# Cross-attention of a decoder: scores on half the contraction rows, values products in column pairs

### What is the reference?

```python
def _L1_xattn_ref(query, key, value, Wq, bq, Wk, bk, Wv, bv, Wo, bo):
    ...
    q = proj(query, Wq, bq)      # (B, 16, S, 16)
    k = proj(key, Wk, bk)        # (B, 16, 77, 16)
    v = proj(value, Wv, bv)
    attn = jnp.einsum('bhqd,bhkd->bhqk', q, k) / jnp.sqrt(jnp.float32(Dh))
    attn = jax.nn.softmax(attn, axis=-1)
    out = jnp.einsum('bhqk,bhkd->bhqd', attn, v)
    ...
    return jnp.einsum('bsd,ed->bse', out, Wo) + bo
```

### What does the change do?

The eight heads of a half are seen as two sets of four. The two score matmuls contract only the 64 rows of their own four heads: rows 0 to 63 for the first, rows 64 to 127 for the second. The 616 positions are cut anew: two chunks of 128 that belong to the first four heads, one of 104 that holds the last 52 positions of both sets, and two chunks of 128 of the second four heads. The four chunks that belong to one set are transposed and multiplied in pairs (first set, second set), each matmul writing only the 64 output rows of its set; the shared chunk writes all 128. The mask for the values matrix is made by four selects on GpSimd instead of two.

```diff
-LASTR = HC * LC - 4 * P
+H4 = HC // 2
+REST = H4 * LC - 2 * P
+CHUNK = (0, P, 2 * P, 2 * P + 2 * REST, 3 * P + 2 * REST)
+ROWS = (P, P, 2 * REST, P, P)
+PAIRED = (0, 3, 1, 4, 2)
...
                 for q in range(2):
-                    mm = pe.matmul(PS[:, 2 * (n % 2) + q, 0:4 * LC], qTx[g % 2][:, k, P * j:P * j + P],
-                                   Kbd[:, k, g // 2, 4 * q:4 * q + 4, :].rearrange("p h l -> p (h l)"), start=True, stop=True)
+                    rows = slice(64 * q, 64 * q + 64)
+                    mm = pe.matmul(PS[:, 2 * (n % 2) + q, 0:4 * LC], qTx[g % 2][rows, k, P * j:P * j + P],
+                                   Kbd[rows, k, g // 2, 4 * q:4 * q + 4, :].rearrange("p h l -> p (h l)"), start=True, stop=True)
...
-                for c in range(NC5):
-                    rows = LASTR if c == NC5 - 1 else P
-                    mm = pe.transpose(PS[0:rows, 4 + c // 4, P * (c % 4):P * (c % 4) + P], e[:, P * c:P * c + rows], ident)
+                for c, i in enumerate(PAIRED):
+                    mm = pe.transpose(PS[0:ROWS[i], 4 + c // 4, P * (c % 4):P * (c % 4) + P], e[:, CHUNK[i]:CHUNK[i] + ROWS[i]], ident)
...
                 for c in tiles:
-                    rows = LASTR if c == NC5 - 1 else P
-                    mm = pe.matmul(bank(b0 + k)[:, cols], Vx[0:rows, g // 2, k, c, :], PTx[g % 2][0:rows, NC5 * k + c, cols], start=(c == 0), stop=(c == NC5 - 1))
+                    i = PAIRED[c]
+                    if c < 4:
+                        cut = slice(64 * (c % 2), 64 * (c % 2) + 64)
+                        pe.matmul(PS[cut, b0 + k, cols], Vx[:, g // 2, k, i, cut], PTx[g % 2][:, NC5 * k + c, cols], start=(c < 2), stop=False)
+                    else:
+                        mm = pe.matmul(bank(b0 + k)[:, cols], Vx[0:2 * REST, g // 2, k, i], PTx[g % 2][0:2 * REST, NC5 * k + c, cols],
+                                       start=False, stop=True)
...
                     if m == 0:
-                        xa_values(g - 1, 0, range(0, 3))
+                        xa_values(g - 1, 0, range(0, 4))
                     if m == 1:
-                        xa_values(g - 1, 0, range(3, NC5))
-                        xa_values(g - 1, 1, range(0, 1))
+                        xa_values(g - 1, 0, range(4, NC5))
+                        xa_values(g - 1, 1, range(0, 2))
                     if m == 2:
-                        xa_values(g - 1, 1, range(1, NC5))
+                        xa_values(g - 1, 1, range(2, NC5))
```

More of the change, by code:

```diff
@@ L382, in _ @@
             pool.wait_ge(sem("l1_mask"), 4)
[L383 to L387, removed]
+            for n, (i0, i1) in enumerate(((0, 3), (3, NC5))):
+                pool.affine_select(out=vmask[:, i0:i1], in_=vmask[:, i0:i1], compare_op=ALU.is_ge, fill=0.0, base=CHUNK[i0],
+                                   pattern=[[P, i1 - i0], [-LC, HC]], channel_multiplier=1).then_inc(sem("l1_mask"), 1)
+                pool.wait_ge(sem("l1_mask"), 5 + 2 * n)
+                pool.affine_select(out=vmask[:, i0:i1], in_=vmask[:, i0:i1], compare_op=ALU.is_ge, fill=0.0, base=LC - 1 - CHUNK[i0],
+                                   pattern=[[-P, i1 - i0], [LC, HC]], channel_multiplier=-1).then_inc(sem("l1_mask"), 1)
             pool.wait_ge(sem("ffn_b_in"), 16)
@@ L619, in p_evac @@
                 act.activation(PTx[g % 2][:, NC5 * k:NC5 * k + 4, P * j:P * j + P], bank(4).rearrange("p (c n) -> p c n", c=4), ACT.Copy)
-                act.activation(PTx[g % 2][0:LASTR, NC5 * k + 4, P * j:P * j + P], bank(5)[0:LASTR, 0:P], ACT.Copy).then_inc(sem("xa_pT"), 1)
+                act.activation(PTx[g % 2][0:2 * REST, NC5 * k + 4, P * j:P * j + P], bank(5)[0:2 * REST, 0:P], ACT.Copy).then_inc(sem("xa_pT"), 1)
             def o_evac(g, k, half=None):
@@ L980, in _ @@
                     mem_norm(g - 1)
-            dve.wait_ge(sem("l1_mask"), 6)
+            dve.wait_ge(sem("l1_mask"), 8)
             for c in range(KD):
@@ L993, in _ @@
             for n, i in enumerate((4, 0, 1, 2, 3)):
-                rows = LASTR if i == NC5 - 1 else P
+                rows = ROWS[i]
                 dve.wait_ge(sem("l1_v_mm"), n + 1)
@@ L1570, in context_values @@
                         mm = pe.matmul(bank(V_BANK[i])[0:rows, D * b:D * b + D],
-                                       ctxR[:, b, k].rearrange("p h l -> p (h l)")[:, P * i:P * i + rows], WvT[:, k, :], start=(k == 0), stop=(k == KD - 1))
+                                       ctxR[:, b, k].rearrange("p h l -> p (h l)")[:, CHUNK[i]:CHUNK[i] + rows], WvT[:, k, :], start=(k == 0), stop=(k == KD - 1))
                 mm.then_inc(sem("l1_v_mm"), 1)
```

### What did one profiled run look like?

How to read it: one execution, slowest core, us unless ns; L and a number is a source line. 1 busy time by engine, 2 the same in 40 slices (tenths; PEclk the granted TensorE clock), 3 DMA queues, 4 the chain that set the end, 5 groups by cost and what they waited for, 6 DMA issues and landing times.

```text
span 878.3 us, 11330 instructions
## 1 busy us (share of the span) xinstructions
PE 764.4 (87%) x4105; PEld 446.5 (51%) x4105; DVE 543.4 (62%) x1120; ACT 553.1 (63%) x941; POOL 188.3 (21%) x214
## 2 busy tenths in 40 slices
PE   4974899999999989999699999679899979994397
PEld 2642122222222228988588888346556844441286
DVE  4899334342412118869821647878977567898886
ACT  3555799999999981423221341475777533598991
POOL 1678000000000002306000402384544200000002
PEclk9997899999999999999899999889999989998599
DMA  7200000000150220202053200002000000000002
GB/s 204 91 0 1 1 1 37 1 37 1 42 188 1 70 69 1 96 1 97 1 192 114 78 1 1 0 1 72 10 28 1 1 1 0 1 0 0 1 24 72
DMA packets 23582, 33.76 MB, mean 38 GB/s; under 512 B 3074, under 2 KB 20328, under 8 KB 23400
## 3 DMA queue, kind: packets, MB, share of 16 engines
q1 hardware_dynamic: 23384, 32.92, 11.3%
q10 hardware_dynamic: 144, 0.13, 0.1%
HBM read 28.59 MB, written 4.46 MB: 38 GB/s over the span
## 4 chain that ended last, share of the span: by engine, by line
PE 39%; ACT 31%; DVE 21%; issue 6%; POOL 1%; SPq 1%; DMA 1%; DVEq 0%; POOLq 0%; ACTq 0%
ACT arena L518 24%; PE banks L1812 5%; PE banks L1804 5%; PE banks L1605 5%; PE banks L1593 5%; PE banks L1705 3%; PE banks L1677 2%; DVE arena L893 2%; DVE arena L901 2%; DVE arena L1185 2%; PE banks L1502 2%; DVE arena L773 1%; ACT arena L695 1%; ACT arena L681 1%; PE banks L1625 1%
## 5 line engine op out<-in xcount | busy, mean ns | idle before, releaser
L518 ACT ACTIVATE arena<-banks 128x1024 f32<-128x1024 f32 x256 | 236.3, 1060 | 10.0 <-PE banks L1352 7.5
L1366 PE MATMUL banks<-arena 128*32 128x512 f32 x1024 | 138.1, 611 | 2.3 <-ACT arena L518 0.8
L342 POOL TENSOR_SCALAR arena<-arena 128x2 f32<-128x2 f32 (+1 forms) x38 | 10.0, 263 | 474.1 <-DVE arena L896 474.1
L1352 PE MATMUL banks<-arena 64*128 64x512 f16 x512 | 89.3, 389 | 11.9 <-ACT arena L518 8.0
L1804 PE MATMUL banks<-arena 128*128 128x512 f32 x192 | 85.9, 610 | 3.8 <-DVE arena L1196 3.7
L609 ACT ACTIVATE arena<-banks,arena 128x77 f32<-128x77 f32 x256 | 58.9, 363 | 22.1 <-DVE arena L1109 22.1
L1352 PEld LDWEIGHTS banks<-arena 64*128 64x128 f16 x512 | 22.9, 93 | 95.9 <-ACT arena L518 78.1
L1812 PE MATMUL banks<-arena 128*128 128x256 f32 x192 | 44.5, 397 | 26.6 <-ACT arena L716 26.6
L1804 PEld LDWEIGHTS banks<-arena 128*128 128x128 f32 x192 | 37.4, 196 | 51.7 <-issue 48.7
L1605 PE MATMUL banks<-arena 128*128 128x256 f32 x256 | 58.1, 389 | 5.8 <-DVEq L1031 5.8
L1605 PEld LDWEIGHTS banks<-arena 128*128 128x128 f32 x256 | 49.9, 196 | 13.1 <-issue 6.2
(11 more groups left out here) (221 smaller groups left out, 1407.4 us busy)
## 6 DMA issues: line engine op xcount, KB each, us to landing
arena<-in_L_ffn_w SPq DMA_DIRECT2D x16, 1024.0 KB, 7.4
w_kept<-arena SPq DMA_DIRECT2D x3, 768.0 KB, 3.3
arena<-w_kept SPq DMA_DIRECT2D x3, 768.0 KB, 5.1
arena<-in_x SPq DMA_DIRECT2D x4, 512.0 KB, 8.1
out_x<-arena SPq DMA_DIRECT2D x3, 512.0 KB, 2.9
arena<-in_L_ffn_b SPq DMA_DIRECT2D x1, 1024.0 KB, 9.0
arena<-in_L_ffn_w_gate SPq DMA_DIRECT2D x1, 768.0 KB, 7.4
arena<-in_L_ffn_w_up SPq DMA_DIRECT2D x1, 768.0 KB, 9.1
```

The source lines that it names most:

```text
L518: act.activation(PT[kt % 2][:, half], PS[:, 2 * (n % 3):2 * (n % 3) + 2, :], ACT.Exp, scale=DH ** -0.5 / QK_UP ** 2).then_inc(sem("exp_don ...
L1352: mm = pe.matmul(bank(2 * (n % 3) + h), KT[u % 2][64 * h:64 * h + 64, P * kt:P * kt + P], QT[u % 2][64 * h:64 * h + 64, 512 * half:512 * h ...
L1366: mm = pe.matmul(PS[32 * j:32 * j + 32, 6, :], VS[w][:, kt, h, :], PT[kt % 2][:, half, h, :], start=(kt == 0), stop=(kt == TB - 1))
```

### How long did it take before?

| what | before |
|---|---|
| median of 3 runs | 878.62 us (876.58 to 883.43) |
| profiled execution | 880.1 us, span 878.3 us |
| TensorE matmuls busy | 764.4 us, 87% of the span |
| VectorE busy | 543.4 us, 62% |
| ScalarE busy | 553.1 us, 63% |
| GpSimd busy | 188.3 us, 21% |
| score matmuls, line 1677 | 128 records, 43.1 us busy, 553.1 to 685.1 us |
| values matmuls, line 1705 | 100 records, 604.2 to 700.8 us |

### What was predicted before the run?

TensorE was taken to bound cross-attention from about 637 us, VectorE to set the pace before. Gains of 7.5, 3.5 and 2.5 us summed to 13.5, rounded to 12.5 for imperfect pairs: 866 us, range 860 to 873.

### Did it help?

Run time stayed within half a per cent, down by 0.29%.

| | before | after |
|---|---|---|
| median of 20 runs | 879.0 us (876.33 to 883.96) | 876.99 us (872.99 to 880.05) |
| ratio to before | | 0.9971, 95% interval 0.9959 to 0.9982 |
| span of the profiled execution | 878.3 us | 873.5 us |
| TensorE matmuls busy | 764.4 us | 752.3 us |
| score matmuls busy, same 128 records | 43.1 us | 30.1 us |

The kernel is 0.29% faster, about 2.5 us by the ratio, where 12.5 us were forecast. The two spans differ by more than that, but 3 us of their 4.8 lie before and behind cross-attention, where the change touches only the mask and the values matrix, and little of that; the stage itself is 1.6 us shorter in the profiles.

A forecast was written before the change was run, and what follows sets the result against it.

The forecast's parts named there:

- The forecast of 30 us: TensorE work removed in cross-attention: 16.6 us from score matmuls over 32 turns plus 13.8 us from values products, roughly 30 us.
- 0.52 us less a turn: Cross-attention scores: paired matmuls overlap, so a turn falls from 1.04 to about 0.52 us, 16.6 us over 32 turns.
- The values term: Cross-attention values products: five chunks cost as much as three, so two fifths of about 34.6 us go, 13.8 us.
- blocks of self-attention: Evidence for overlap: four 64-row matmul records of 512 columns in 0.61 us; eight 32-row-writing records in 1.07, serially 3.46 us.
- imperfect pairs: Allowance on the whole sum: 13.5 us less, rounded to 12.5 us in case pairs overlap imperfectly.
- its way to a slower kernel: 64-row fp32 pairs don't overlap while TensorE's new gaps lower its clock, ending near 886 us; slower by over 1%: 0.04.
- The share on the path: Of roughly 30 us of TensorE work removed, only 12.5 us was forecast to shorten the kernel's time.
- From the score turn near 637 us to about 688 us: Cross-attention, 637 to 689 us: about 13 us of TensorE work goes, but ScalarE becomes the next limit; 7.5 us gained.
- the tail: From 689 us nothing else overlaps: two fifths of four half-width values products of 2.16 us go, 3.5 us.
- Before 637 us: Cross-attention before 637 us: VectorE sets the pace and only latency shrinks, 2.5 us gained.

### Why was the prediction wrong?

The direction was right and the size was not: paired matmuls in cross-attention (two score matmuls on 64 rows each, and values matmuls on 64 columns each) were forecast to take 12.5 us off the kernel, and it took 876.99 us against 879.0 us, a ratio of 0.9971 (0.9959 to 0.9982), about 2.5 us.

**The main cause is a term that was mis-sized: TensorE shed about 16 us of work, not 30.** The forecast of 30 us let two 64-row fp32 score matmuls take half the time of two 128-row ones, 0.52 us less a turn. The overlap itself came. But each turn now goes from 128-row matmuls to 64-row ones and back, and that is not free. When both score matmuls of a turn were put on the same 64 rows, so that they can't overlap, the four records took 1.23 us instead of 1.04 and the unchanged transposes behind them 0.70 us instead of 0.55: 0.33 us a turn. Overlap gives 0.51 us back (1.23 to 0.72), the net of scores and transposes is 0.17 us (1.59 to 1.42), and over 32 turns that is 5.4 us instead of 16.6. The Trainium skill, on its page TensorEngine Tiling (Array Packing), section Tiling Modes, states that changing the tiling mode, and not just the tile, drains TensorE; that the change costs 0.33 us a turn here agrees.

**The values term was too large for the same reason.** A group of four tiles has two whole products. They took 2.58 + 2.58 + 3.44 = 8.60 us before and, in the changed kernel at full clock, 1.87 + 0.86 + 1.01 + 1.01 + 1.06 = 5.81 us, where three fifths would be 5.2; three such groups save 8.4 us instead of 10.3. With only the values in pairs, the four 128-row score records right behind a pair took 1.23 us, and 1.04 us behind 128-row matmuls. A half-width product went from 2.16 to 1.01 + 0.63 = 1.64 us, so four of them save 2.1 us instead of 3.5. Scores and values together come to 15.9 us. **The step that failed** is thus the price of a pair: the forecast took both pairs as overlapping at no further cost, from blocks of self-attention, and set 1 us aside for imperfect pairs. The cost of going between shapes hadn't been looked for, though its own row hints at it: eight fp32 records of 512 columns that write 32 rows each took 1.07 us, where four of them abreast would make a quarter of 3.46 us, 0.86 us.

**The second cause is the clock.** The forecast had a lower clock only in its way to a slower kernel, together with pairs that don't overlap, at 886 us for both, a price it didn't work out, and let it take nothing from the likeliest case. In fact the clock fell although the pairs overlap. TensorE, with less to do, waited for ScalarE for 2.60 us ahead of the turn at 637 us, where it had waited 1.73 us, and ran at half speed behind that (transposes 1.26 us, where they take 0.70 us behind the other score pairs); the granted clock was 0.88 from 637 to 650 us and 0.74 from 676 to 689 us, and 1.00 in both before. With matmuls by zeros put into the gaps the clock was 1.00 from 600 us on and the changed kernel took 873.07 us, ratio 0.9931 (0.9905 to 0.9958), some 3.5 us faster; the same matmuls in the kernel before gained nothing (1.0015, 0.9999 to 1.0031). The Trainium skill, TensorE: Matmul & The Clock Gate, section Part 1, has the array at 1.2 GHz when idle and at 2.4 GHz when busy; the two lengths of one block, 3.78 us for eight projection records and 1.99 us with the gaps filled, agree. That the gaps by themselves lower the clock is argued, not shown: matmuls in them change both the waits and the work around them, and the length of a gap alone doesn't decide, as a wait of 2.25 us with only the values in pairs was followed by full clock and one of 1.90 us with only the scores in pairs by half speed.

**The share on the path was about right in sum, and partly by luck.** The forecast let 12.5 of 30 us reach the end, 41%. By that share 15.9 us give 6.6 us, and with the gaps filled the kernel gained 0.69% of 879 us, 6.1 us. The clock takes some 3.5 us of it, and 2.5 us remain. The terms agree less well, as far as one profiled execution of each kernel tells. From the score turn near 637 us to about 688 us 7.5 us were forecast, and the stretch went from 50.4 us to 49.8, or to 45.5 with the gaps filled: 0.6 us gained, or 4.9. In the tail 3.5 us were forecast and 2.1 gained (13.8 to 11.7 us), all that its TensorE work shrank by, so that nothing else overlaps there held. Before 637 us 2.5 us were forecast and nothing was gained: 84.3 us before, 85.4 after, 85.1 with filling. Half-speed blocks lie on the chain in that stretch too (eight query records in 5.22 us instead of 3.45 after the change, sixteen records of the convolution's projection in 5.32 us instead of 3.72 with filling); why nothing else of this term came stays open. So of the 10 us that were missing the clock took some 3.5, and with it out of the way 2.6 and 1.4 us are still missing in the two stretches where the work came out smaller than forecast; most of the rest is the term before 637 us.

VectorE and ScalarE alone don't explain the shortfall: were they the limit throughout, more matmuls couldn't have made the kernel faster. They do open the gaps: both waits ahead of the half-speed stretches from 637 and from 678 us ended on ScalarE, and from 663 to 676 us VectorE was busy for 11.98 of 13 us.

**The parts tried alone fit.** With the values pairs alone the kernel took 876.38 us (0.9970, 0.9953 to 0.9987), as fast as with both; with the score pairs alone 879.34 us (1.0004, 0.9990 to 1.0018), no gain at all. Whether the score pairs are worth anything beside filling was not settled: 873.07 us with them and 875.5 us without, with intervals that overlap (0.9905 to 0.9958 and 0.9931 to 0.9973).

### What carries over to other kernels?

A pair of half-height matmuls between full-height ones has to be priced with the way in and out: here 0.33 us a visit, and a visit of four short records keeps only a third of its overlap (0.17 of 0.51 us). That more records of one shape in a row would keep more of it is what this price suggests; no run tried it. Read the block behind the changed one too, since a cost of switching shows up there, in instructions that nobody touched. When TensorE loses work in a stage where other engines already make it wait, compare the granted clock and the gaps of both traces before booking the freed time as gain.

### What did the runs show of the hardware?

- The change between 128-row and 64-row matmuls cost 0.19 us on the way in (1.23 against 1.04 us) and 0.15 us on the way out (0.70 against 0.55 us), with no overlap in play. With only the values in pairs, the four 128-row score records behind a values pair took 1.23 and 1.24 us too, so 64-column matmuls have such a cost as well.
- Two fp32 matmuls on separate halves of the rows overlapped fully but for this: 1.23 us one after the other, 0.72 us side by side.
- More work made TensorE's stage shorter: with zero matmuls in the gaps, cross-attention took 142.3 us instead of 146.9 us in the profiles. Zeros were enough for a granted clock of 1.00 from 600 us on; from 553 to 575 us it was 0.69.
- Half-speed stretches followed gaps of 2.60 and 2.62 us (both pairs), 1.90 and 2.44 us (only the scores in pairs), 2.05 us (both score matmuls on the same 64 rows) and 1.91 us (only the values in pairs, with filling). The clock stayed full behind gaps of 1.73 us (before) and of 1.91 and 2.25 us (only the values in pairs). So the length of the last gap doesn't decide by itself. A kernel with 128-row score matmuls is among the slow ones, so 64-row matmuls aren't needed for it; whether they make it likelier no run separates.
